# New order of the opening constants and of the first batch's side work in an attention and expert kernel

### What does this kernel compute?

```python
q, k, v = (split_heads(x @ W + b) for W, b in ((Wq, bq), (Wk, bk), (Wv, bv)))
attn = einsum('bhqd,bhkd->bhqk', q, k) / sqrt(32) + alibi       # -slope * (511 - key position)
attn = where(causal, attn, lowest)
out = einsum('bhqk,bhkd->bhqd', softmax(attn), v) @ Wo + bo     # heads put together again
x = layernorm(x + out)
probs = softmax(x @ Wr + br); top_w, top_idx = top_k(probs, 1)
h = silu(x @ Wg[e]) * (x @ Wu[e])                               # e = top_idx of the token
x = layernorm(x + (h @ Wd[e]) * top_w)
```

### Which lines change?

On GpSimd the causal mask and the counting constants are made ahead of the low parts of Wv and Wo. Wo is split in four pieces, one for each block of 128 rows, after bv's; the router's weight comes last. The loads of Wo and of the second batch's x are issued behind the first stacks (the per-head Q and K operands). TensorE runs three filler matmuls ahead of the first K and ten ahead of the first Q, into the banks that those jobs then overwrite. In the plan, the first batch's budget goes from 370 to 345 ns, its V jobs are queued earlier, the second batch's turns begin in the third group of heads, and a turn (xT, x1t, OT) that has begun is finished in the same half step, over the budget if need be. `UP_STEPS` moves the second expert weight's split one step later, behind the last unit's probabilities, in pairs of pieces.

```diff
-UP_STEPS = (14, 18)
+UP_STEPS = (14, 19)
-SHARE = ((370,) * GPB, (440, 580, 590, 450), ...)
+SHARE = ((345,) * GPB, (440, 580, 590, 450), ...)
 # make_plan, work
-        while (left if last_half else budget > 0 and (left or queue)):
+        while (left if last_half else budget > 0 and (left or queue) or half and left and now_job[0] in ("xT", "x1t", "OT")):
 # make_plan, rank
-        if job[0] == "V" and g % GPB:
-            return (3, 1, 3)[g % GPB - 1]
+        if job[0] == "V" and (g % GPB or not g):
+            return (3, 3, 1, 3)[g % GPB]
 # make_plan, step 0 of a group of heads g (batch b, group m of it)
                 if g == 0:
-                    queue.extend([("K", 1), ("Q", 1), ("bv_wo", 0)])
-                elif m == 0:
+                    queue.extend([("K", 1), ("Q", 1), ("bv_wo", 0), ("V", 1, 0), ("V", 1, 1)])
+                elif m == 0 and b > 1:
                     queue.appendleft(("V", g // 2, 1))
-                elif m == 1 and b or g == 2:
+                elif m == 1 and b:
                     queue.appendleft(("V", b * GPB // 2 + 1, 1))
-                if m == GPB - 1 and b + 1 < NB:
+                if m == GPB - 1 and 0 < b < LAST:
                     next_x = b + 1
                     queue.append(("V", (g + 1) // 2, 0))
+            if g == GPB - 2 and step == VL - 1:
+                next_x = 1
+                queue.extend([("V", GPB // 2, 0), ("V", GPB // 2, 1)])
...
-                    queue.extend([("K", 2), ("Q", 2), ("V", 1, 0)])
+                    queue.extend([("K", 2), ("Q", 2)])
 # sync
             load_weight(WV, 1)
-            load_weight(WO, 0)
-            for j in range(QT):
-                load_x(1, j)
             for h in (0, 1):
                 load_first_stack(h, WK, ("K", 0))
             for h in (0, 1):
                 load_first_stack(h, WQ, ("Q", 0))
+            load_weight(WO, 0)
+            for j in range(QT):
+                load_x(1, j)
 # tensor
+            def wake(n, job, columns):
+                if plan.before[job] is not None:
+                    pe.wait_ge(s_side_dve, plan.number[plan.before[job]])
+                for _ in range(n):
+                    pe.matmul(side_banks[plan.bank[job]][:, :], w_hi[WK][:, 0, 0:P], columns, start=True, stop=True)
             for job in list(plan.number)[0:KT + 4]:
+                if job == ("K", 0):
+                    pe.wait_ge(s_whi, w_count[WK, 0])
+                    wake(3, job, w_hi[WK][:, :, 0:P])
+                if job == ("Q", 0):
+                    wake(10, job, xT_hi[:, 0, :])
                 side(job, 0, len(cost_of(job)))
 # gpsimd
             split_weight(WK)
             split_weight(WQ)
-            split_weight(WV)
-            pool.wait_ge(s_w[WO, 0], 16)
-            pool.tensor_copy(w_hi[WO][:, :, :], ...)
-            pool.tensor_tensor(w_lo[WO][:, :, :], ...)
-            ... (the router's weight split, before_r and ones_r)
+            pool.wait_ge(s_const2, 16 * 5)
             pool.wait_ge(s_set, 1)
             ... (causal, in two operations)
+            pool.tensor_copy(before_r[:, :], before[:, :])
+            pool.tensor_copy(ones_r[:, :], ones[:, :]).then_inc(s_counting, 1)
+            split_weight(WV)
             ... (oT_hi and oT_lo from bv)
+            pool.wait_ge(s_w[WO, 0], 16)
+            for k in range(KT):
+                pool.tensor_copy(w_hi[WO][:, k, :], w_raw[:, WO, k, :]).then_inc(s_wo_hi, 1)
+                pool.wait_ge(s_wo_hi, k + 1)
+                pool.tensor_tensor(w_lo[WO][:, k, :], ...).then_inc(s_wo, 1)
+            ... (the router's weight split)
...
-                    first = b * GPB * PER_GROUP - 1 if b else PER_GROUP
+                    first = b * GPB * PER_GROUP - 1 if b else PER_GROUP + QT
...
-                for e, step in enumerate(UP_STEPS):
-                    if 0 <= u - U + PER_GROUP - step < KT:
-                        split_up(0, e, [u - U + PER_GROUP - step])
+                if 0 <= u - U + PER_GROUP - UP_STEPS[0] < KT:
+                    split_up(0, 0, [u - U + PER_GROUP - UP_STEPS[0]])
+                if 0 < u - U + PER_GROUP - UP_STEPS[1]:
+                    k = 2 * (u - U + PER_GROUP - UP_STEPS[1] - 1)
+                    split_up(0, 1, [k, k + 1])
```

More of the change, by code:

```diff
@@ L161 @@
 KQ_STEP, KQ_DUE = 2, 9
-SHARE = ((370,) * GPB, (440, 580, 590, 450), (440, 580, 590, 450), (400, 440, 470, 500), (700,))
+SHARE = ((345,) * GPB, (440, 580, 590, 450), (440, 580, 590, 450), (400, 440, 470, 500), (700,))
 X_LOAD = 3
@@ L756, in side @@
                         pe.wait_ge(s_bv, 1)
-                        pe.wait_ge(s_wo, 1)
+                    pe.wait_ge(s_wo, (i1 - 1) // 3 + 1)
                     mm = products(bank[:, :], lambda k: oT_hi[:, k, :], lambda k: oT_lo[:, k, :],
@@ L772, in side @@
                         pe.wait_ge(s_side_dve, done("OT", t))
-                        pe.wait_ge(s_wo, 1)
+                        pe.wait_ge(s_wo, KT)
                     mm = products(bank[:, :], lambda k: oT_hi[:, k, :], lambda k: oT_lo[:, k, :],
@@ L1642, in gpsimd @@
             split_weight(WQ)
-            split_weight(WV)
-            pool.wait_ge(s_w[WO, 0], 16)
[L1645 to L1648, removed]
             pool.wait_ge(s_const2, 16 * 5)
[L1650 to L1653, removed]
             pool.wait_ge(s_set, 1)
-            pool.tensor_copy(before_r[:, :], before[:, :])
-            pool.tensor_copy(ones_r[:, :], ones[:, :]).then_inc(s_counting, 1)
             pool.wait_ge(s_ident, 16)
@@ L1667, in gpsimd @@
             pool.tensor_tensor(oT_lo[:, :, :], bv_cols, oT_hi[:, :, :].bitcast(F32), ALU.subtract).then_inc(s_bv, 1)
+            pool.wait_ge(s_w[WO, 0], 16)
+            for k in range(KT):
+                pool.tensor_copy(w_hi[WO][:, k, :], w_raw[:, WO, k, :]).then_inc(s_wo_hi, 1)
+                pool.wait_ge(s_wo_hi, k + 1)
+                pool.tensor_tensor(w_lo[WO][:, k, :], w_raw[:, WO, k, :], w_hi[WO][:, k, :].bitcast(F32),
+                                   ALU.subtract).then_inc(s_wo, 1)
+            pool.tensor_copy(wr_split[:, :, 0, :], wr[:, :, :]).then_inc(s_wr_hi, 1)
+            pool.wait_ge(s_wr_hi, 1)
+            pool.tensor_tensor(wr_split[:, :, 1, :], wr[:, :, :], wr_split[:, :, 0, :].bitcast(F32),
+                               ALU.subtract).then_inc(s_wr, 1)
             def add_bias_to_x(b, j):
@@ L1693, in head_values @@
                 if hd == 0:
-                    pool.wait_ge(s_wo, 1)
+                    pool.wait_ge(s_wo, KT)
                     pool.wait_ge(s_counting, 1)
```

### What did one profiled run look like?

How to read it: one execution, slowest core, us unless ns; L and a number is a source line. 1 busy time by engine, 2 the same in 40 slices (tenths; PEclk the granted TensorE clock), 3 DMA queues, 4 the chain that set the end, 5 groups by cost and what they waited for, 6 DMA issues and landing times.

```text
span 1225.2 us, 25935 instructions
## 1 busy us (share of the span) xinstructions
PE 1153.7 (94%) x7712; PEld 1032.9 (84%) x7712; DVE 727.9 (59%) x1969; ACT 591.6 (48%) x1485; POOL 519.3 (42%) x660
## 2 busy tenths in 40 slices
PE   6898999999999988999999999999999999999994
PEld 5687877887888766899889989988988998998993
DVE  4565676657767755464664655466365466546565
ACT  3587876777787774442333233233232323323354
POOL 5866755755576564530330231133033023113336
PEclk9899998999999988899999999999999999999998
DMA  9223333223333222532222313212222231321312
GB/s 291 54 57 74 75 92 87 53 53 95 84 87 74 70 61 87 155 113 70 61 79 70 104 44 85 82 54 85 71 82 58 70 103 45 88 78 53 87 37 103
DMA packets 105374, 100.10 MB, mean 82 GB/s; under 512 B 10271, under 2 KB 79519, under 8 KB 105248
## 3 DMA queue, kind: packets, MB, share of 16 engines
q1 hardware_dynamic: 100064, 87.18, 26.4%
q0 software_dynamic: 3040, 9.18, 2.3%
q10 hardware_dynamic: 2144, 2.10, 0.6%
HBM read 64.74 MB, written 9.18 MB: 60 GB/s over the span
## 4 chain that ended last, share of the span: by engine, by line
PE 50%; POOL 6%; DMA 3%; issue 2%; ACT 2%; DVE 1%; SPq 0%; POOLq 0%; ACTq 0%; DVEq 0%
PE bank L959 36%; PE bank L984 8%; POOL up_lo L1715 5%; PE bank L971 3%; DMA up_raw<-in_Wu_dram 3%; PE bank L699 1%; ACT up_hi L1114 1%; PE bank L933 1%; POOL out_dram L1797 0%; DMA y<-x_scratch,row_token 0%; SPq L623 0%; DVE oT_lo L1318 0%; PE bank L850 0%; PE bank L885 0%; PE bank L798 0%
## 5 line engine op out<-in xcount | busy, mean ns | idle before, releaser
L1715 POOL TENSOR_TENSOR up_lo<-up_raw,up_hi 128x256 fp32r<-128x256 f32 x241 | 171.2, 745 | 487.5 <-ACT up_hi L1114 487.2
L959 PE MATMUL bank<-up_hi,xsT_hi 128*128 x1216 | 356.8, 293 | 9.9 <-POOL up_lo L1715 7.7
L959 PE MATMUL bank<-up_hi,xsT_lo 128*128 x1216 | 345.2, 284 | 0.0
L959 PE MATMUL bank<-up_lo,xsT_hi 128*128 x1216 | 345.1, 284 | 0.0
L1526 DVE SCALAR_TENSOR_TENSOR h_tok<-bank,row_weight,silu 128x128 f32<-128x128 f32 x304 | 93.4, 347 | 297.8 <-ACT silu L1216 297.8
L1706 POOL TENSOR_TENSOR pT_lo<-probs,pT_hi 128x512 fp32r<-128x512 f32 (+1 forms) x192 | 211.0, 1106 | 131.2 <-ACT pT_hi L1091 130.2
L959 PEld LDWEIGHTS bank<-up_hi,xsT_hi 128*128 128x128 f32 x1216 | 233.8, 192 | 16.7 <-issue 16.4
L1216 ACT ACTIVATE silu<-bank 128x256 f32<-128x256 f32 (+1 forms) x160 | 59.6, 372 | 368.9 <-PE bank L959 368.9
L959 PEld LDWEIGHTS bank<-up_hi,xsT_lo 128*128 128x128 f32 x1216 | 234.7, 193 | 0.3
L959 PEld LDWEIGHTS bank<-up_lo,xsT_hi 128*128 128x128 f32 x1216 | 234.2, 193 | 0.0
L1543 DVE TENSOR_TENSOR y<-bank,y 128x512 f32<-128x512 f32 x295 | 198.8, 689 | 0.3
(11 more groups left out here) (192 smaller groups left out, 2087.8 us busy)
## 6 DMA issues: line engine op xcount, KB each, us to landing
stack<-qk SPq DMA_DIRECT2D x180, 128.0 KB, 2.4
up_raw<-in_Wg_dram SPq DMA_DIRECT2D x64, 256.0 KB, 3.6
up_raw<-in_Wu_dram SPq DMA_DIRECT2D x64, 256.0 KB, 4.1
down_raw<-in_Wd_dram SPq DMA_DIRECT2D x64, 256.0 KB
x_tok<-in_x_dram SPq DMA_DIRECT2D x16, 256.0 KB, 3.8
x_scratch<-res SPq DMA_DIRECT2D x12, 256.0 KB, 2.4
w_raw<-in_Wo_dram SPq DMA_DIRECT2D x1, 1024.0 KB, 8.6
stack<-max_row SPq DMA_DIRECT2D x64, 2.0 KB
```

Of the source, the lines that this page charges most:

```text
L959: mm = pe.matmul(bank[:, n * 2 * P:(n + 1) * 2 * P], a[:, s, k, :], up_w[w][k][:, :, :].rearrange("p a f -> p (a f)")[:, bass.ds(at, 2 * P ...
L1715: pool.tensor_tensor(up_w[1][k][:, e, :], up_raw[:, idx % NUPS, k, :, :].rearrange("p g f -> p (g f)"), up_w[0][k][:, e, :].bitcast(F32), ...
```

### What were the times without the change?

| | before |
|---|---|
| median of 3 runs | 1218.64 us |
| range of the runs | 1216.35 to 1228.2 us |
| the profiled execution's own time | 1227.01 us |
| span of the profiled execution | 1225.2 us |
| mean granted TensorE clock | 0.97 |
| TensorE busy | 1153.7 us (94%) |
| VectorE busy | 727.9 us (59%) |
| ScalarE busy | 591.6 us (48%) |
| GpSimd busy | 519.3 us (42%) |

### What did the forecast say?

TensorE, busy 94% of the span in a fixed order, was taken to bound the kernel. The opening's terms gave -4.2 us and the spread side work -2 us, in all -6 us: 1212.5 us, range 1203 to 1221.

### Did it help?

The kernel needs nearly the same time, 0.48% less.

| | before | after |
|---|---|---|
| median of 20 runs each | 1222.22 us | 1215.74 us |
| range | 1214.49 to 1228.2 us | 1211.97 to 1220.77 us |
| the profiled execution's own time / span | 1227.01 / 1225.2 us | 1214.71 / 1212.9 us |
| mean granted TensorE clock of it | 0.97 | 0.98 |
| TensorE busy | 1153.7 us (94%) | 1149.1 us (95%) |

The ratio of the two kernels' times is 0.9952 with a 95% interval of 0.9937 to 0.9967: 5.9 us faster (0.0048 of 1222.2). Timed again on another chip it was 0.9947 (0.9929 to 0.9966). The two profiled executions differ by 12.3 us; 4.8 us of that lie behind the first expert matmul (503.2 to 1225.2 us before, 495.7 to 1212.9 us after), where the program is the same, so that part is scatter. The traces are compared stage by stage.

A forecast was written before the change was run, and what follows sets the result against it.

The forecast's parts named there:

- The mask made earlier: Before the first masked scores: TensorE's wait for GpSimd's mask goes, -4.7 us; an estimated 2 us wait returns at first low probabilities.
- The clock dip behind the mask's wait: TensorE between 40 and 50 us, clock 0.69: work at half rate loses about 2.1 us, which should be won.
- The dip ahead of the first scores: Clock of 0.83 over 10 us before the first scores: the fillers should spare it, winning 1.7 us.
- The ten fillers: Ahead of Q, where TensorE did not wait: at 0.23 us from start to start they cost 2.3 us.
- The spread side work: Between 80 and 100 us, 3.7 us idle at clock 0.91: spreading may win half of that, -2 us.
- The late split and the finished turns: Later split of the second expert weight, and short turns of side work: both taken as zero.
- The way to a slower kernel: Later Q delays first stacks and rearranged side work opens gaps, each with a clock dip like 2.1 us: about 1225 us.

### Why the forecast of 1212.5 us came out near, by another way than it reasoned

The forecast was 6 us less, and the measured ratio, 0.9952, is 5.9 us less; the median, 1215.74 us, lies in the range of 1203 to 1221. (The forecast started from 1218.64 us, the median of three runs; twenty gave 1222.22 us.) The sum agrees, its largest terms do not. **The main cause of the gain is the new plan of side work, not the opening:** with the old opening and the new plan the kernel took 0.9956 of the time before (0.9933 to 0.9980, -5.4 us); with the new opening and the old plan 0.9982 (0.9960 to 1.0003), which is not told apart from no change. These intervals overlap, but the traces agree with them. From the first head's row of maxima to that of the sixth group, with the same work within three matmuls of some 695, it is 121.7 us before, 121.1 us with the new opening alone, 115.7 us with the new plan of the first batch's side work alone, and 116.6 us with the whole change. And from the second to the sixth group, into which the new plan leaves some 21 matmuls less, all seven profiled executions with that plan take 92.0 to 93.1 us and the three with the old one 97.8 to 99.3 us, whatever the opening.

- *The mask made earlier, -4.7 us, with a wait of 2 us given back: failed.* The mask was ready at 30.2 instead of 40.8 us and its wait went. But GpSimd ended its constants at 43.2 us, no earlier than before (42.6), and TensorE waited 2.64 us for the first low probabilities, the next product of that queue. Between 27 and 57 us its idle time fell only from 5.32 to 4.16 us. With the mask alone moved ahead the ratio was 1.0002 (0.9982 to 1.0022). Where the give-back goes was foreseen; that it leaves no gain in the timed runs was not. With Wo's split placed behind the first low probabilities, that wait became several smaller ones, on GpSimd and VectorE, and 4.95 us of those 30 stayed idle; there GpSimd first waited 4.03 us for ScalarE and then worked from 39.0 to 55.4 us without a pause.
- *The clock dip behind the mask's wait, -2.1 us: failed.* The clock fell behind the new wait likewise, to 0.66 between 40 and 50 us after 0.69.
- *The dip ahead of the first scores, -1.7 us: the clock as forecast, a gain in time not shown.* 0.83 became 1.00 between 20 and 30 us. Without the ten fillers it was 0.66 and 0.83 in two executions, but the kernel took no longer (next item).
- *The ten fillers, +2.3 us: failed.* They did take 2.3 us, but behind Q TensorE had waited for the low part of Wv until 21.07 us anyway. With them it still waited 1.40 us there and began V at 21.63 us, so none of their time lay on the path; without them it waited 3.18 and 3.71 us and began V at 22.10 and 21.34 us. (In one other execution with them V did not wait and began at 19.88 us.) On one chip the kernel took 1216.00 us with the ten and 1215.94 us without.
- *The spread side work, -2 us: mis-sized, and the main cause.* The forecast looked at one stretch, 80 to 100 us. From the second to the sixth group of heads the time fell from 99.3 to 92.0 us, with 3.4 us less idle time and the clock at 1.00 instead of 0.98; part of the rest is work moved ahead. Two of the three steps that had no side work, where TensorE had waited for ScalarE and for a stack's DMA, now hold the second batch's turns, and V follows right behind them. The new budget and order of the first batch's side work alone gave 0.9969 (0.9948 to 0.9991, -3.8 us).
- *The late split and the finished turns, 0: the split failed.* ScalarE's 1.32 us of splitting stood ahead of the last unit's high probabilities; behind them, TensorE's wait fell from 2.15 to 0.94 us, and the stage from the last group to the router's count from 61.5 to 59.4 us. The wait is 2.15 us in all four profiled executions with the old split and 0.93 or 0.94 us in all six with the new one. Neither the late split nor the finished turns were timed alone, nor the three fillers or the new order of the loads.

So two errors stood against each other: the opening was credited with 4.2 us and measured 2.2 us (from -4.9 to +0.4 by its interval), the plan with the late split was credited with 2 us and measured 5.4 us (-8.2 to -2.4). That they cancelled so nearly is luck. The way to a slower kernel that the forecast named, a later Q that delays the first stacks, did not come: the first scores began at 27.46 us instead of 28.37. The parts measured alone, -5.4 and -2.2 us, add up to more than the 5.9 us of both, but their intervals are wide enough for that.

### What carries over to other kernels?

An engine that makes constants in program order is a queue: moving one product ahead shortens only its own wait, and the next reader of that queue may stop instead (here 2.64 us after 4.72 us, and no gain from the mask alone), so add up the queue to each reader before a wait is counted as won. In a kernel bound by an in-order matmul engine, look for the steps without side work: there the other engines' latencies show, and here spreading the independent work into them won 3.8 us where mending the largest single wait won nothing that was measured. Filler matmuls ahead of a wait that ends elsewhere cost little and may win little: here 1216.00 us with the ten and 1215.94 us without, though the clock behind them rose from 0.66 and 0.83 to 1.00.

### What did the runs show of the hardware that was not expected?

The first stacks' landing depends on what is queued ahead of them, and not the same each time. With the loads of Wo and of the second batch's x ahead, TensorE waited for the first stacks not at all (before), 0.60, 3.89 and 8.91 us in four profiled executions; with those loads behind, it did not wait in six of six. The first stacks' twelve loads issued by SP took a median of 5.7 to 6.8 us from issue to landing in the four, and 2.0 to 3.0 us in the six. Part of the 8.91 us is TensorE's own earlier arrival: the first scores began at 28.37, 29.30, 31.59 and 33.24 us in the four. The Trainium skill ("DMA: Bandwidth & Descriptors", Queues, rings and completion order) says that an issuing engine's row is one ring on each DMA engine, and that descriptors are consumed in ring order; the four executions agree with a stack standing behind 2 MB of loads, though not with a fixed price.

VectorE's low part of a piece of Wv, for which V waits, took from 1.23 to 4.47 us in the ten profiled executions, and it hung on which of two engines began first. Timeline of it and of GpSimd's scaling of Wq, in the changed kernel's first execution:

```profile
16.77 3.51 POOL L1637 TENSOR_TENSOR w_raw<-w_raw,qscale 128x1536 f32<-128x1536 f32 x1
16.96 4.42 DVE L1306 TENSOR_TENSOR w_lo<-w_raw,w_hi 128x1024 fp32r<-128x1024 f32 x1 [0.19 <-ACT w_hi L1035]
```

and when it was timed again:

```profile
16.76 1.23 DVE L1306 TENSOR_TENSOR w_lo<-w_raw,w_hi 128x1024 fp32r<-128x1024 f32 x1 [0.19 <-ACT w_hi L1035]
16.95 4.41 POOL L1637 TENSOR_TENSOR w_raw<-w_raw,qscale 128x1536 f32<-128x1536 f32 x1
```

Whichever began first took 1.23 us (VectorE) or 3.4 to 3.5 us (GpSimd), in all ten, and the other ended 1.1 us (VectorE) or 3.4 us (GpSimd) after it, about as if it had run alone from there. In eight executions GpSimd began first and V started at 21.07 to 22.10 us; in two VectorE did, and V started at 18.34 us (without the fillers) and 19.88 us (with them).

A gap does not have one price in the clock. Two executions of the kernel without the ten fillers waited 1.78 and 1.40 us for the first low probabilities. Busy time between 40 and 50 us in the first:

```profile
40.00:50.00 10.00, 7.94 (x41) 7.09 (x40) 5.02 (x18) 6.61 (x14) 8.65 (x12) 0.74 0.54 118
```

and in the second:

```profile
40.00:50.00 10.00, 8.32 (x56) 7.14 (x56) 6.33 (x24) 7.90 (x17) 8.49 (x11) 1.00 0.55 120
```

Here the longer wait had the dip, and waits of 2.64, 3.0 and 3.25 us at the same place in three other executions were followed by 0.66 or 0.67, so the length of the wait is not ruled out as the reason. But ahead of V the same two executions waited 3.18 and 3.71 us, and the clock between 20 and 30 us was 0.66 and 0.83: there the longer wait had the smaller dip. The Trainium skill ("TensorE: Matmul & The Clock Gate", Part 1: The HAM clock gate) calls the gate's observation free-running, not started with the kernel; the waits ahead of V agree with that, at 0.66 and 0.83. The sixth group began at 150.4 and 145.7 us, a scatter of 4.7 us in one program, nearly as much as the whole change.
